# First weight pieces on a second DMA queue, conditioning matmuls among the first products, and a third pair that begins with its two first products

## What was changed

The four chunks of the first weight block are loaded, split and waited for one by one instead of in twos, and the first two of them are issued by ScalarE. SyncE issues the first x block ahead of the conditioning pack. The second and third conditioning matmuls stand after the first and the second plain product; attention, the bias mix and the mixing move one product back. In pair 2 (`PLAIN_PAIRS`, the third pair) P1 and P2 come ahead of the mix of pair 0, and the rest is reordered with it. SyncE stores the weight sums ahead of loading the first x tiles.

```diff
-PIECE_KC = 2
-PIECES = [(b, c) for b in B_BLOCKS for c in range(0, HK, PIECE_KC)]
+PIECES = [(b, c, 1 if b == (0, 0) else 2) for b in B_BLOCKS for c in range(0, HK, 1 if b == (0, 0) else 2)]
...
-WARM = (20, 5, 5, 15)
+WARM = (28, 24)
...
+            load_first(0, 0)
             sp.dma_start(cond_all[:], cond_pack).then_inc(cond_in, 16)
-            load_first(0, 0)
-            load_w(0)
-            load_w(1)
-            load_first(0, 1)
...
             load_w(2)
             load_w(3)
+            load_first(0, 1)
+            load_first(0, 2)
...
-            sp.wait_ge(wn_summed, WN + 1)
-            for i in range(2):
-                load_x(i, i)
             sp.wait_ge(ws_hi_ready, 1)
             sp.wait_ge(ws_lo_ready, 1)
             for g, part in enumerate((ws_hi, ws_hi, ws_lo)):
                 sp.dma_start(ws_dram[g, :, :].rearrange("c (b o) -> (c b) o", o=P), part[:].bitcast(F32)).then_inc(ws_out, 16)
+            for i in range(2):
+                load_x(i, i)
...
+            for n in range(2):
+                b, c, size = PIECES[n]
+                act.dma_start(w_raw[:, RAW[b], c:c + size, :], wa[B_BLOCKS.index(b)][:, c:c + size, :]).then_inc(w_in[n], 16)
             act.wait_ge(warm_ready, 1)
             act.activation(warm[:, 0:1], warm[:, 0:1], ACT.Gelu).then_inc(warmed, 1)
+            x_first_high(0, 0)
+            w_high(0)
             act.wait_ge(h1_summed, 1)
             act.activation(h1[:], cond_ps[:, 0:BATCH], ACT.Gelu, bias=cond_part["b0"]).then_inc(h1_ready, 1)
-            x_first_high(0, 0)
+            for n in range(1, 4):
+                w_high(n)
...
             keep_warm(WARM[1])
-            pe.wait_ge(h1_ready, 1)
-            pe.matmul(cond_ps[:, BATCH:2 * BATCH], cond_part["w1"], h1[:], start=True, stop=True).then_inc(h2_summed, 1)
-            keep_warm(WARM[2])
-            pe.wait_ge(h2_ready, 1)
-            pe.matmul(cond_ps[0:BATCH, 128:128 + NMIX], h2[:], cond_part["w2"], start=True, stop=True).then_inc(logits_summed, 1)
-            keep_warm(WARM[3])
...
             plain(0, 0)
+            pe.wait_ge(h1_ready, 1)
+            pe.matmul(cond_ps[:, BATCH:2 * BATCH], cond_part["w1"], h1[:], start=True, stop=True).then_inc(h2_summed, 1)
+            plain(0, 1)
+            pe.wait_ge(h2_ready, 1)
+            pe.matmul(cond_ps[0:BATCH, 128:128 + NMIX], h2[:], cond_part["w2"], start=True, stop=True).then_inc(logits_summed, 1)
+            plain(0, 2)
             attention()
-            plain(0, 1)
-            plain(0, 2)
+            plain(0, 3)
             mix_bias()
             for n in range(3):
                 mixing(n)
-            plain(0, 3)
+            plain(0, 4)
             mixing(3)
-            for n in range(4, NPLAIN):
+            for n in range(5, NPLAIN):
                 plain(0, n)
...
             plain(1, 7)
-            for i in range(2):
-                for h in range(NH):
-                    mix_z(0, i, h)
 
             def body(q):
                 products(q, "P1")
+                if is_pair(q, PLAIN_PAIRS):
+
+                    products(q, "P2")
+                    for i in range(2):
+                        for h in range(NH):
+                            mix_z(0, i, h)
+                    for i in (1, 0):
+                        mix_p(1, i)
+                    products(q, "P6")
+                    mix_z(1, 0, 0)
+                    products(q, "P7")
+                    mix_z(1, 0, 1)
+                    products(q, "P5")
+                    mix_z(1, 1, 0)
+                    products(q, "P3")
+                    mix_z(1, 1, 1)
+                    products(q, "P4")
+                    return
                 for i in (1, 0):
                     mix_p(q - 1, i)
                 products(q, "P2")
```

More of the change, by code:

```diff
@@ L395, in load_w @@
             def load_w(n):
-                (j, half), c = PIECES[n]
-                sp.dma_start(w_raw[:, RAW[j, half], c:c + PIECE_KC, :], wa[B_BLOCKS.index((j, half))][:, c:c + PIECE_KC, :]).then_inc(w_in[n], 16)
+                b, c, size = PIECES[n]
+                sp.dma_start(w_raw[:, RAW[b], c:c + size, :], wa[B_BLOCKS.index(b)][:, c:c + size, :]).then_inc(w_in[n], 16)
             def load_wn(n):
@@ L439, in load_raw12 @@
                 sp.dma_start(x_half(0, 1), x_t[q][:, 0, XC:]).then_inc(raw12_in, 16)
+            load_first(0, 0)
             sp.dma_start(cond_all[:], cond_pack).then_inc(cond_in, 16)
-            load_first(0, 0)
-            load_w(0)
-            load_w(1)
-            load_first(0, 1)
-            sp.dma_start(b2_sb[:], b2.to_broadcast([BATCH, NMIX])).then_inc(b2_in, 16)
-            load_first(0, 2)
-            load_first(0, 3)
             load_w(2)
             load_w(3)
-            sp.dma_start(bias_k_sb[:], bias_k).then_inc(bias_k_in, 16)
+            load_first(0, 1)
+            load_first(0, 2)
+            sp.dma_start(b2_sb[:], b2.to_broadcast([BATCH, NMIX])).then_inc(b2_in, 16)
+            load_w(4)
+            load_w(5)
+            load_first(0, 3)
             sp.dma_start(const_all[:], consts).then_inc(const_in, 16)
             sp.dma_start(starts_i[:], starts.to_broadcast([P, NLORA + 1])).then_inc(starts_in, 16)
+            sp.dma_start(bias_k_sb[:], bias_k).then_inc(bias_k_in, 16)
             sp.dma_start(up_raw[:], up_b).then_inc(up_raw_in, 16)
-            load_w(4)
-            load_w(5)
+            load_w(6)
+            load_w(7)
             sp.wait_ge(mixw_cleared, 1)
@@ L459, in _ @@
                 sp.dma_start(mixw_sb[b * CHAN:(b + 1) * CHAN, :, b, :], mixw).then_inc(mixw_in, 16)
-            load_w(6)
-            load_w(7)
+            load_w(8)
+            load_w(9)
             load_wn(0)
@@ L609, in w_high @@
             def w_high(n):
-                b, c = PIECES[n]
+                b, c, size = PIECES[n]
                 act.wait_ge(w_in[n], 16)
-                act.activation(wa_hi[:, HI[b], c:c + PIECE_KC, :], w_raw[:, RAW[b], c:c + PIECE_KC, :], ACT.Copy).then_inc(w_hi_ready, 1)
+                act.activation(wa_hi[:, HI[b], c:c + size, :], w_raw[:, RAW[b], c:c + size, :], ACT.Copy).then_inc(w_hi_ready, 1)
             def t_op_high(k, made):
@@ L650, in z12_high @@
                 act.wait_ge(c12_made, q)
+                act.wait_ge(half_done, half_by(q - 1, 0, 1))
                 z_high("12", u[:, 0, :, :])
@@ L701, in plain_high @@
                 z_high(name, group)
+            for n in range(2):
+                b, c, size = PIECES[n]
+                act.dma_start(w_raw[:, RAW[b], c:c + size, :], wa[B_BLOCKS.index(b)][:, c:c + size, :]).then_inc(w_in[n], 16)
             act.wait_ge(warm_ready, 1)
             act.activation(warm[:, 0:1], warm[:, 0:1], ACT.Gelu).then_inc(warmed, 1)
+            x_first_high(0, 0)
+            w_high(0)
             act.wait_ge(h1_summed, 1)
             act.activation(h1[:], cond_ps[:, 0:BATCH], ACT.Gelu, bias=cond_part["b0"]).then_inc(h1_ready, 1)
-            x_first_high(0, 0)
+            for n in range(1, 4):
+                w_high(n)
+            x_first_high(0, 1)
             act.wait_ge(h2_summed, 1)
             act.activation(h2[:], cond_ps[:, BATCH:2 * BATCH], ACT.Gelu, bias=cond_part["b1"]).then_inc(h2_ready, 1)
-            w_high(0)
-            w_high(1)
-            x_first_high(0, 1)
+            x_first_high(0, 2)
+            w_high(4)
+            w_high(5)
             act.wait_ge(top_ready, 1)
@@ L715, in _ @@
                            accum_out=exp_sum[:, 0:1]).then_inc(exp_ready, 1)
-            x_first_high(0, 2)
             x_first_high(0, 3)
-            w_high(2)
-            w_high(3)
             act.wait_ge(diag_ready, 1)
@@ L723, in _ @@
             act.activation(up_hi[:], up_raw[:], ACT.Copy).then_inc(up_hi_ready, 1)
[L724 to L727, removed]
             plain_high("11", acc_a, plain_by(0, 0, 1, 0))
@@ L730, in _ @@
             w_high(7)
-            for n in range(3):
+            plain_high("21", acc_x, plain_by(0, 1, 1, 0))
+            act.wait_ge(agg_b_summed, 1)
+            act.activation(agg_b_hi[:], cond_ps[0:BATCH, 0:CHAN], ACT.Copy).then_inc(agg_b_hi_ready, 1)
+            w_high(8)
+            w_high(9)
+            for n in range(4):
                 evict_mix(n)
-            plain_high("21", acc_x, plain_by(0, 1, 1, 0))
-            evict_mix(3)
             for n in range(3):
@@ L779, in _ @@
             left_high_first("S2", 1, 1)
+            z12_high(1)
             z11_high(1)
-            z12_high(1)
+            copy_p1(PLAIN_PAIRS)
             blk_high(1, 0)
+            for i in (1, 0):
+                t_high(1, i)
             def body(q):
@@ L786, in body @@
                 z21_high(q - 1)
-                left_high(q, "A22", None if is_pair(q, PLAIN_PAIRS) else (q - 1, "P4"))
                 if is_pair(q, PLAIN_PAIRS):
                     act.wait_ge(mix_summed, OG // 2)
+                    left_high(q, "A22", None)
+                else:
```

(77 more changed lines are left out.)

## The program it belongs to

```python
h = gelu(cond @ W0 + b0); h = gelu(h @ W1 + b1)            # (64, 128)
att = softmax(h @ W2 + b2)                                  # (64, 8)
agg_w = einsum('bk,koi->boi', att, weight)                  # one 64x64 matrix per batch
agg_b = att @ bias_k
c = einsum('boi,bih->boh', agg_w, x) + agg_b[:, :, None]    # x: (64, 64, 1024)
y = einsum('bsd,od->bso', c, W) + bias                      # W: (1024, 1024)
y = y + low-rank term (x A^T) B^T of the batch's adapter (3 adapters of rank 16, or none)
out = x + y
```

## Baseline

| | before |
|---|---|
| time, median of 3 (us) | 435.23 (433.19 to 435.47) |
| time of the profiled execution (us) | 434.7 |
| its span (us) | 433.0 |
| busy: TensorE matmul, VectorE, ScalarE (us) | 420.6, 319.8, 159.7 |
| DMA, mean over the span (GB/s) | 177 |
| first product begins (us from the span's start) | 10.33 |

### Profiler output for the unedited kernel

How to read it: one execution, slowest core, us unless ns; L and a number is a source line. 1 busy time by engine, 2 the same in 40 slices (tenths; PEclk the granted TensorE clock), 3 DMA queues, 4 the chain that set the end, 5 groups by cost and what they waited for, 6 DMA issues and landing times.

```text
span 433.0 us, 9683 instructions
## 1 busy us (share of the span) xinstructions
PE 420.6 (97%) x3131; PEld 405.1 (94%) x3131; DVE 319.8 (74%) x604; ACT 159.7 (37%) x302; POOL 2.5 (1%) x12
## 2 busy tenths in 40 slices
PE   5999998999999999999999999999999999999996
PEld 4999996989999999999999999999999999999994
DVE  2897975578696886869687786868678686958665
ACT  4697944214141322424142332514233241413311
POOL 2000000000000000000000000000000000000000
PEclk8899998999999999999999999999999999999999
DMA  7998762855447474463738454463736446374455
GB/s 236 344 332 227 235 175 59 261 158 176 140 167 183 136 227 148 156 170 109 200 114 236 139 188 138 123 202 113 224 136 203 136 139 193 126 190 136 142 165 206
DMA packets 37535, 76.74 MB, mean 177 GB/s; under 512 B 15096, under 2 KB 17308, under 8 KB 37520
## 3 DMA queue, kind: packets, MB, share of 16 engines
q1 hardware_dynamic: 37520, 76.55, 57.7%
HBM read 57.76 MB, written 18.77 MB: 177 GB/s over the span
## 4 chain that ended last, share of the span: by engine, by line
PE 83%; DMA 9%; DVE 3%; ACT 2%; SPq 2%; issue 1%; DVEq 0%; ACTq 0%
PE group_a L1193 37%; PE group_x L1193 27%; PE out_ps L1221 9%; PE out_ps L1228 3%; DMA wn_sb<-in_w_rows 2%; PE group_a L1166 2%; DMA out<-xo 2%; DMA raw<-in_x_t 2%; PE group_x L1166 1%; DMA w_raw<-in_wa 1%; DMA ws_scratch<-ws_lo 1%; DMA b_sel<-ws_scratch 1%; PE t_ps L1210 1%; PE spare_ps L1210 1%; DVE xo L934 1%
## 5 line engine op out<-in xcount | busy, mean ns | idle before, releaser
L1193 PE MATMUL group_a<-wa_hi,xs 128*128 128x268 f32 x896 | 175.8, 287 | 0.0
L1193 PEld LDWEIGHTS group_a<-wa_hi,xs 128*128 128x128 f32 x896 | 143.4, 188 | 1.9
L1193 PE MATMUL group_x<-wa_hi,xs 128*128 128x268 f32 x672 | 132.5, 287 | 0.0
L1193 PE MATMUL group_a<-wa_lo,xs 128*128 128x268 f32 x448 | 128.2, 286 | 0.0
L1193 PEld LDWEIGHTS group_x<-wa_hi,xs 128*128 128x128 f32 x672 | 107.5, 188 | 0.7
L1193 PE MATMUL group_x<-wa_lo,xs 128*128 128x268 f32 x336 | 96.2, 286 | 0.0
L628 ACT ACTIVATE xs<-raw 128x512 fp32r<-128x512 f32 x84 | 52.5, 625 | 96.4 <-PE group_x L1193 58.7
L1193 PEld LDWEIGHTS group_a<-wa_lo,xs 128*128 128x128 f32 x448 | 84.5, 189 | 1.8
L1193 PEld LDWEIGHTS group_x<-wa_lo,xs 128*128 128x128 f32 x336 | 63.3, 188 | 0.7
L636 ACT ACTIVATE z_hi<-u 128x536 fp32r<-128x536 f32 x45 | 29.3, 654 | 93.2 <-PE out_ps L1228 82.3
L864 DVE TENSOR_TENSOR xs<-raw,xs 128x512 fp32r<-128x512 f32 x84 | 57.5, 684 | 1.4 <-ACT xs L628 1.4
(11 more groups left out here) (129 smaller groups left out, 453.0 us busy)
## 6 DMA issues: line engine op xcount, KB each, us to landing
xo<-in_x SPq DMA_DIRECT2D x32, 512.0 KB, 3.7
out<-xo SPq DMA_DIRECT2D x30, 512.0 KB, 2.7
b_sel<-up_scratch SPq DMA_DIRECT2D x64, 192.0 KB
raw<-in_x_t SPq DMA_DIRECT2D x36, 256.0 KB, 4.5
raw<-in_x_t SPq DMA_DIRECT2D x14, 512.0 KB, 5.4
w_raw<-in_wa SPq DMA_DIRECT2D x8, 536.0 KB, 7.7
wn_sb<-in_w_rows SPq DMA_DIRECT2D x8, 512.0 KB, 5.8
mix_scratch<-mix SPq DMA_DIRECT2D x1, 1024.0 KB, 7.2
```

The source lines that it names most:

```text
L1193: mm = pe.matmul(group[:, part, 0:PART], xs[:, place, x_part, own], w_part[:, c, cols], start=(c == 0 and k == 0), stop=(c == HK - 1 and k ...
```

## Timing with the edit

Change in run time: +0.83%.

The changed kernel takes 438.36 us (438.20 to 439.61, four runs) against 435.30 us for the kernel before on the same chip: a ratio of 1.0083, 95% interval 1.0048 to 1.0117. It is about 3 us slower.

A forecast was written before the change was run, and what follows sets the result against it. Nearly the whole span was taken as bound by TensorE's matmul stream, which waits for data in the first 90 us. 2 us early plus 1.4 us in the third pair made 3.4 us less: 431.8 us, 8 in 10 between 428.6 and 434.3.

The forecast's parts named there:

- The step that failed is the one that kept 2 of 4 us early on: Second pair: product stream arriving 4 us earlier stalls some 2 us behind row block, its sum and an eviction; 2 stay.
- The 4 us counted for the start: First 2.2 us weight wait removed and, with unbroken warm-up, most of the first product's 2.1 us: about 4 us.
- 2.1 had been counted: First product: 5.08 us against 2.97 for a later one; most of the 2.1 us was to go.
- The third pair, with two products ahead of the first mix, was to win 1 to 1.5 us: Third pair: P1 and P2 cover waits at the first mix, less a new refill wait; nets 1 to 1.5 us.
- The 3.1 us that the prediction set against the first mix: Third pair's first mix: 3.1 us wait for the first tiles' ranks and sums, covered by 5.9 us of work.
- the new wait is 1.8 us and not 3: Refill for the next pair's second tile: three products stand between instead of four, about 3 us of new wait.
- the 0.8 us for an eviction: Third pair's first mix: about 0.8 us wait for its eviction, also covered by P1 and P2.
- its own terms, 3.9 us less 3: Third pair: 3.1 us and about 0.8 us of waits covered, against about 3 us of new refill wait.
- The slower way that the prediction named: First transfers share bandwidth; conditioning pack, mixing and store slip; refill wait outweighs the gain: 437.8 us; slower had chance 0.09.

## Afterwards

### Why the prediction was wrong

The forecast was 3.4 us less; the kernel took about 3 us more. The main cause: the matmuls of the second pair need `p_sel`, low-rank columns that VectorE picks from the quadrants of the first pair, each behind its eviction by ScalarE, and the change delays them by about 3 us on two paths at once. In the kernel before the last `p_sel` was ready at 43.63 us and TensorE took it up at 43.69 us; in the changed kernel TensorE gets there at 46.85 us, and its plain products end 3.12 us later (69.31 us instead of 66.19).

The first path runs over SyncE's queue. The store of the mixed matrices goes out at 34.70 us instead of 31.54; behind it stands a row block of the weights (summed from 43.46 us instead of 40.57), and behind that sum, on ScalarE, the eviction of the last quadrant (44.52 us instead of 41.63). VectorE makes the last `p_sel` behind it (its timeline after the change):

```profile
46.25 0.26 DVE L925 TENSOR_TENSOR p_sel<-p_sum,const_all 128x96 f32<-128x96 f32 x1
```

The second path is VectorE's backlog from the late conditioning. TensorE waits 1.8 us for an earlier `p_sel`, and the product behind it takes 4.73 us instead of 2.96, together some 3.6 us. In the changed kernel this path ends last, but only about 0.3 us behind the first, whose `p_sel` is ready at 46.51 us.

Two parts of the change cause this, each enough by itself. With only the conditioning put back ahead of the products the backlog's wait was gone and the store still went out at 34.59 us: 438.01 us. With only the first transfers put back the backlog's wait stayed: 438.89 us. With the conditioning ahead and the old order on SyncE's queue the kernel took 436.06 us, which is not told from the kernel before. That the store sets the end of the plain products where there is no backlog is read from traces: in nine of eleven kernels that end comes 34.5 to 35.1 us after the store; no run moved the store alone.

The step that failed is the one that kept 2 of 4 us early on. It took the transfers and the mixing as fixed in time and asked only how long an earlier product stream would stand in front of them. In place of 2 us kept, 3.1 us were lost by the end of the plain products, as the change moves the transfers and the engines' work itself:

- Conditioning. The second conditioning matmul stands behind a product, and the GELU that waits for it stands ahead of the splits of an x block and a weight block in ScalarE's order. ScalarE idles 4.59 us. VectorE is busy for 0.05 of the 4.5 us from 10.9 us on, against 3.41 us before, and pays it back as the backlog above. With the splits moved ahead of the GELU its wait fell to 0.9 us and 2.8 us appeared one product later, where the late row block holds it, so the kernel stayed at 438.23 us. The mixing, placed one product back, begins at 24.98 us instead of 22.07, but in the changed kernel the store does not wait for it: its last eviction ends at 32.80 us, 1.9 us ahead of the store.
- First transfers. The sum priced what arrives first and not what stands behind it. In the changed kernel the last two weight pieces hold SyncE for 4.99 us instead of 2.92, and everything issued after them is late. A kernel with only the new order and the third pair changed, the conditioning ahead of the products as before and all pieces on one queue, stored the mix at 33.62 us and took 436.99 us, 1.3 us more than the kernel before. Why SyncE is held stays open: with the old order and the late conditioning the same two pieces held it for 4.81 us.

The 4 us counted for the start, for faster first pieces and a first product at full pace, were mis-sized as well. The first product began only 0.33 us earlier, at 10.00 us. The conditioning pack, put behind an x block and beside two pieces on another queue, landed at 6.70 us (its matmul ran at 3.17 us before), and 24 warm-up matmuls stood behind it although the product's first operands were ready at 7.94 us. The warm-up was not unbroken: TensorE idled 2.5 us in it, where it had idled 1.8 us before, and the first product took 4.31 us, 0.8 us less than before, where 2.1 had been counted. By the end of the second product 1.4 us were gained, and by 31.7 us less than 0.1 us was left.

The third pair, with two products ahead of the first mix, was to win 1 to 1.5 us: a wait for ranks and sums at that mix goes, and a wait for their refill, for the second tile of the next pair, grows. The mechanism was right on both sides: the first mix no longer waits, and the refill is 2.8 us late instead of 1.0. The sizes were not. The 3.1 us that the prediction set against the first mix are two waits, 2.1 us there and 1.0 us at that refill; the new wait is 1.8 us and not 3; and the 0.8 us for an eviction stands in no wait of this stretch (TensorE's only such wait, in both kernels, comes after 420 us); its own terms, 3.9 us less 3, would have given 0.9. The clock was left out on both sides. Behind the wait at the first mix the granted clock fell before too (0.74 from 66 to 72.5 us), and seven matmuls came 0.43 us apart instead of 0.23, some 1.4 us; behind the longer refill wait the next product takes 4.67 us, 1.5 us more than one at full clock. So 3.5 us won stand against 3.3 us lost and a new wait of 0.4 us for VectorE, about 0.2 us lost by this estimate; from the last plain product to the end of the fourth pair's first product the changed kernel measured 0.4 us more. This part alone gave 435.69 us against 434.79, ratio 1.0018 (0.9995 to 1.0042): no gain shows.

The slower way that the prediction named, a late conditioning pack with the mixing and its store slipping behind it, to 437.8 us, had a chance of 0.09. It is near in time and right that the store slips, but not in the path: in the changed kernel the store waits for SyncE's queue and not for the mixing, and with the pack landing 2.3 us after its issue, as before, the kernel with the first transfers put back still took 438.89 us. A part of the sign could have been had from the diff and the profile: the mixing is placed one product back, 2.97 us, while the store had only 1.6 us to spare behind the mixing, and the prediction itself had found that the chain behind that store is what the second pair waits for.

The Trainium skill, "DMA: Bandwidth & Descriptors", section "Issuing engines are not separate DMA queues", says that transfers begun on different engines run on the same 16 DMA engines and interleave, so that a second queue saves issue time only. The traces agree that they interleave: with the conditioning ahead of the products and the two pieces on ScalarE's queue the conditioning pack took 5.6 us to land, and with them on SyncE's behind it 4.3 us.

### What to carry to other kernels

When work is moved from ahead of a long stream to within it, follow each thing that it feeds to the last one, on every engine's queue: an operation that waits in an in-order queue holds all behind it, also what was ready. Where a later stage is set by a chain of transfers, ask first what moves that chain: here 1.4 us gained ahead of it were gone by 31.7 us, and 3.16 us of delay in it stood against 3.12 us at the end of the plain products. Where two parts of a change each delay the same stage, undoing one shows nothing; undo both before either is cleared.

### What was not expected of the hardware

A granted clock of 1.00 can be no reading at all. In the changed kernel the window from 10 to 15.5 us shows 1.00, yet TensorE begins 6 to 7 matmuls of 268 columns in each microsecond from 10 to 13 us and 10 to 11 after that. One-microsecond windows of the changed kernel (columns as above):

```profile
11.00:12.00 1.00, 1.00 (x7) 1.00 (x6) 0.00 (x0) 0.00 (x0) 0.00 (x0) 1.00 1.02 395
...
14.00:15.00 1.00, 1.00 (x11) 1.00 (x10) 0.00 (x0) 0.48 (x2) 0.00 (x0) 1.00 0.82 290
```

The first clock record of this trace begins at 12.77 us, just where the pace rises. In the kernel before, whose records cover that time, the same matmuls start at 6 to 7 per microsecond from 11 to 14 us at a recorded 0.50 (1.2 GHz). So the first product most likely ran at that level here too; the pace, and not the 1.00, tells it.

A wait of TensorE was not followed by a lower clock in every run. Behind the 1.8 us wait of the changed kernel the clock fell. In the kernel with the third pair put back, waits of 1.6 and 2.9 us in the same stretch were followed by products at a recorded 1.00, and the product behind the second took 2.98 us. What decides it was not found.

Landing times of the same transfers moved more than was thought: the longer of the two transfers of the mixing weights took 9.7 us in the kernel before and 13.5 us in the changed one, at the same place in the queue. The order is not the whole of it, as with the old order and the late conditioning it took 11.1 us.
